# A mixture-of-experts layer up to its first expert job: normalization scaled on ScalarE, the first shared group inside the head, routing by two maxima, and ranks by one accumulated count

**Trace summary.** How to read it: one execution, slowest core, us unless ns; L and a number is a source line. 1 busy time by engine, 2 the same in 40 slices (tenths; PEclk the granted TensorE clock), 3 DMA queues, 4 the chain that set the end, 5 groups by cost and what they waited for, 6 DMA issues and landing times. The chain is left out here.

```text
span 1327.6 us, 22312 instructions
## 1 busy us (share of the span) xinstructions
PE 1127.0 (85%) x7009; PEld 1010.4 (76%) x7009; DVE 928.0 (70%) x1847; ACT 675.1 (51%) x1124; POOL 525.5 (40%) x530
## 2 busy tenths in 40 slices
PE   4899799999995389989989988769997999999930
PEld 4888699888995267777777777668986998889930
DVE  5799756665563677987987976777995666666517
ACT  3353366666672155455555456333443666666610
POOL 3200336766763333243243232232004377777520
PEclk9599899999998599999999999956998999999975
DMA  6100236566661300000000000031003465666529
GB/s 226 64 1 17 74 123 201 190 189 195 201 187 64 128 32 33 32 0 32 32 0 32 0 1 1 1 114 46 1 16 92 142 201 190 193 202 190 171 73 351
DMA packets 88136, 133.90 MB, mean 101 GB/s; under 512 B 9060, under 2 KB 57096, under 8 KB 88072
## 3 DMA queue, kind: packets, MB, share of 16 engines
q1 hardware_dynamic: 68256, 87.84, 20.1%
q0 software_dynamic: 14976, 40.91, 9.7%
q10 hardware_dynamic: 4840, 4.36, 1.0%
HBM read 100.05 MB, written 33.03 MB: 100 GB/s over the span
## 5 line engine op out<-in xcount | busy, mean ns | idle before, releaser
L371 POOL DMA_INDIRECT ffn_rows_in<-xn_rows,slot_tokens x156 | 176.3, 1130 | 255.5 <-issue 246.7
L873 PE MATMUL ffn_out_ps<-ffn_w_hi,ffn_h_hi 128*128 128x256 f32 x880 | 254.0, 289 | 7.8 <-DVE ffn_w_lo L243 7.7
L873 PE MATMUL ffn_out_ps<-ffn_w_lo,ffn_h_hi 128*128 128x256 f32 x880 | 250.1, 284 | 0.0
L873 PE MATMUL ffn_out_ps<-ffn_w_hi,ffn_h_lo 128*128 128x256 f32 x880 | 250.0, 284 | 0.0
L379 POOL DMA_INDIRECT slot_y<-ffn_rows_out,slot_outs x156 | 166.2, 1066 | 155.6 <-DVE ffn_rows_out L596 117.2
L491 ACT ACTIVATE ffn_h_hi<-ffn_h 128x512 fp32r<-128x512 f32 (+1 forms) x248 | 139.5, 585 | 126.7 <-PE ffn_out_ps L873 126.6
L565 DVE TENSOR_TENSOR ffn_h_lo<-ffn_h,ffn_h_hi 128x512 fp32r<-128x512 f32 (+1 forms) x248 | 148.1, 627 | 74.0 <-ACT ffn_h_hi L491 73.5
L873 PEld LDWEIGHTS ffn_out_ps<-ffn_w_hi,ffn_h_hi 128*128 128x128 f32 x880 | 169.9, 193 | 11.0 <-DVE ffn_w_lo L243 8.7
L873 PEld LDWEIGHTS ffn_out_ps<-ffn_w_lo,ffn_h_hi 128*128 128x128 f32 x880 | 170.1, 193 | 0.6
L873 PEld LDWEIGHTS ffn_out_ps<-ffn_w_hi,ffn_h_lo 128*128 128x128 f32 x880 | 169.9, 193 | 0.0
L482 ACT ACTIVATE ffn_h<-ffn_hid_ps,job_b 128x512 f32<-128x512 f32 (+1 forms) x184 | 112.2, 622 | 84.9 <-PE ffn_hid_ps L860 72.6
(11 more groups left out here) (285 smaller groups left out, 2667.6 us busy)
## 6 DMA issues: line engine op xcount, KB each, us to landing
ffn_w_in<-in_rw SPq DMA_DIRECT2D x92, 512.0 KB, 3.6
xn_rows<-ffn_early SPq DMA_DIRECT2D x16, 512.0 KB, 2.9
attn_expert_out<-slot_y SPq DMA_DIRECT2D x8, 1024.0 KB, 5.6
ffn_combine_got<-slot_y SPq DMA_DIRECT2D x8, 1024.0 KB, 9.8
ffn_b_in<-in_rb SPq DMA_DIRECT2D x46, 128.0 KB, 4.0
x<-in_x SPq DMA_DIRECT2D x4, 1024.0 KB, 6.9
out_x<-x ACTq DMA_DIRECT2D x8, 512.0 KB, 9.1
ffn_rows_in<-xn_rows,slot_tokens POOLq DMA_INDIRECT x156, 3.4
```

What stands on the lines that cost most here:

```text
L371: pool.indirect_dma_start(rows_in[j.at][:, t, :], None, dram["xn_rows"], bass.IndirectOffsetOnAxis(ap=k.slot_tokens[:, j.cols + t:j.cols + ...
L873: last = pe.matmul(out_ps[:, t // 2, (t % 2) * D:(t % 2 + 1) * D], h[:, c, t * P:(t + 1) * P], w2[:, c, :], start=(c == 0 and n == 0 and t ...
```

**Timings so far.**

| | before |
|---|---|
| time, median of 3 runs | 1331.56 us (1330.09 to 1334.05) |
| the profiled execution | 1329.31 us |
| its span in the profile | 1327.6 us |
| TensorE busy | 1127.0 us (85%) |
| VectorE busy | 928.0 us (70%) |
| ScalarE busy | 675.1 us (51%) |
| GpSimd busy | 525.5 us (40%) |
| mean granted TensorE clock | 0.923 |
| second expert layer: first statistics start | 866.03 us |
| second expert layer: first matmul of the shared expert | 915.50 us |

**Task.**

```python
def _L0_ffn_ref(hidden, router_w, router_b, sw1, sb1, sw2, sb2, rw1, rb1, rw2, rb2):
    ...
    router_logits = flat @ router_w + router_b
    router_probs = jax.nn.softmax(router_logits, axis=-1)
    topk_probs, topk_idx = jax.lax.top_k(router_probs, TOP_K)
    weights = jnp.zeros_like(router_probs).at[jnp.arange(T)[:, None], topk_idx].add(topk_probs)
    sh = jax.nn.gelu(flat @ sw1 + sb1, approximate=False)
    shared_out = (sh @ sw2 + sb2) / N_SHARED
    h1 = jax.nn.gelu(jnp.einsum('td,edh->teh', flat, rw1) + rb1[None], approximate=False)
    expert_out = jnp.einsum('teh,ehd->ted', h1, rw2) + rb2[None]
    mixed = jnp.einsum('ted,te->td', expert_out, weights)
    return (shared_out + mixed).reshape(b, s, d)
x = L0_attn_x
x = x + 0.5 * _L0_ffn_ref(_layernorm(x, axis=-1), ...)
x = x + _L0_attn_ref(_layernorm(x, axis=-1), ...)
x = x + 0.5 * _L0_ffn_ref(_layernorm(x, axis=-1), ...)
```

**Change tried.** Both expert layers change up to their jobs:

- The rows are scaled by ScalarE (a scale and a shift for each token), no longer by VectorE; GpSimd works out the shift. One power-and-shift routine runs for each group, and the split of the shared weights is placed inside that sequence.
- The transposes go into one pair of PSUM banks (two pairs before), the high part is rounded straight from PSUM, and the low part is subtracted from PSUM.
- The router product uses the high and low parts with the router's weights split in two, and runs one group behind the transposes.
- The first product of shared group 0 runs after the third router product; its Gelu on ScalarE is placed one group later.
- The hidden layer cycles over 3 PSUM banks instead of 4; the bank that this frees holds logits, ranks and slot lists.
- The two chosen experts are found by two maxima instead of comparing all pairs of experts; the rank of each pair and the experts' totals come from 33 accumulated bf16 matmuls instead of 2 matmuls and a prefix sum on VectorE.
- The four steps that name slots come one shared group earlier each at the end, the slot lists ahead of the table of jobs and their experts.
- Half the shared expert's second bias is added to x between jobs, one group at a time, and no longer before each shared group's sum.

```diff
+            dve.wait_ge(small_in, 80)
+            dve.tensor_copy(k.router_parts[:, :, 0, :], k.router_w[:, :, :]).then_inc(router_split, 1)
+            dve.wait_ge(router_split, 1)
+            dve.tensor_tensor(k.router_parts[:, :, 1, :], k.router_w[:, :, :], k.router_parts[:, :, 0, :].bitcast(F32), ALU.subtract)
...
-        HB = 4
+        HB = 3
...
+        logit_ps = route_ps[:, :].rearrange("p (t n e) -> p t n e", n=2, e=E)
+        rank_ps = route_ps[:, 0:TE].rearrange("p (t e) -> p t e", e=E)
+        tokens = route_ps[:, TE:TE + E]
+        found_ps = route_ps[:, TE + E:TE + E + 2 * COLS]
...
-            def rsqrt(g, p):
+            def rsqrt(g):
+                p = g % 2
+                if g > 1:
+                    pool.wait_ge(xn_done, g - 1)
                 wait_apart(pool, k, agg_done, g + 1)
                 pool.tensor_scalar(var_eps[:, p, :], mean_var[:, p, :, 1], EPS, None, ALU.add).then_inc(eps_done, 1)
-                pool.wait_ge(eps_done, g + 1)
+                pool.tensor_scalar(shift[:, p, :], mean_var[:, p, :, 0], -1.0, None, ALU.mult).then_inc(eps_done, 1)
+                pool.wait_ge(eps_done, 2 * g + 1)
                 pool.tensor_tensor(rstd[:, p, :], var_eps[:, p, :], k.neg_half[:, 0:GT], ALU.pow).then_inc(rstd_done, 1)
...
+                pool.wait_ge(eps_done, 2 * g + 2)
+                pool.wait_ge(rstd_done, g + 1)
+                pool.tensor_tensor(shift[:, p, :], shift[:, p, :], rstd[:, p, :], ALU.mult).then_inc(shift_done, 1)
+
+            for g in range(G):
+                rsqrt(g)
+                if g == 2:
+                    w.w1_low(pool, 0)
+                if g == 4:
+                    w.w2_low(pool, 0)
...
+            def scale(g):
+
+                p = g % 2
+                if g > 1:
+                    act.wait_ge(x_turned, g - 1)
+                    act.wait_ge(kept[p], 16 * (g // 2))
+                act.wait_ge(shift_done, g + 1)
+                for t in range(GT):
+                    last = act.activation(xn[p][:, t, :], k.x[:, GT * g + t, :], ACT.Identity, scale=rstd[:, p, t:t + 1],
+                                          bias=shift[:, p, t:t + 1])
+                last.then_inc(xn_done, 1)
+
+            def x_high(g):
                 act.wait_ge(x_turned, g + 1)
-                if reuse:
-                    act.wait_ge(logits_done, g - 1)
...
+                act.activation(k.xT_hi[:, :, g * GN:(g + 1) * GN], turn_ps[:, :, :], ACT.Copy).then_inc(hi_done, 1)
...
-            hidden(shared_bias, 0, False)
-            high(0, False)
-            with act.Fori(1, G - 1) as g:
-                hidden(shared_bias, g, True)
+            scale(0)
+            for g in range(G):
+                if g < G - 1:
+                    scale(g + 1)
+                x_high(g)
+                if g == 1:
+                    w.w1_high(act, 0)
+                if g == 2:
+                    w.w2_high(act, 0)
+                if g == 3:
+                    hidden(shared_bias, 0, 0, False)
+                if g == 4:
+                    high(0, False)
+            act.wait_ge(exp_in, 1)
+            act.activation(probs[:, :, :], probs[:, :, :], ACT.Exp).then_inc(exp_out, 1)
+            for g in range(1, G - 1):
+                hidden(shared_bias, g, g, True)
...
-            def x_low(g, p):
+            def x_low(g):
                 dve.wait_ge(hi_done, g + 1)
-                at = bass.ds(g * GN, GN)
-                dve.tensor_tensor(k.xT_lo[:, :, at], xT32[p][:, :, :], k.xT_hi[:, :, at].bitcast(F32),
+                at = slice(g * GN, (g + 1) * GN)
+                dve.tensor_tensor(k.xT_lo[:, :, at], turn_ps[:, :, :], k.xT_hi[:, :, at].bitcast(F32),
                                   ALU.subtract).then_inc(lo_done, 1)
-
...
+                dve.wait_ge(out_taken, GT * g + GT)
                 xg = k.x[:, bass.ds(GT * g, GT), :]
-                dve.tensor_tensor(xg, xg, k.half_sb2[:, :].unsqueeze(1).to_broadcast([P, GT, D]), ALU.add).then_inc(based, 1)
+                dve.tensor_tensor(xg, xg, k.half_sb2[:, :].unsqueeze(1).to_broadcast([P, GT, D]), ALU.add)
...
+            for g in range(G):
+                if k.ffns == 1 and g % 2 == 0:
+                    dve.wait_ge(k.x_in[g // 2], 16)
+                statistics(g)
+                aggregate(g)
+                if g > 1:
+                    x_low(g - 2)
+            x_low(G - 2)
+            x_low(G - 1)
+            low(0)
...
+            link(dve.tensor_tensor(logits[:, :, :], logit_ps[:, :, 0, :], by_expert(k.router_b[:, :]), ALU.add))
+            link(dve.tensor_tensor(logits[:, :, :], logits[:, :, :], logit_ps[:, :, 1, :], ALU.add))
+
+            def highest(out, of, n):
+
+                link(dve.tensor_reduce(top[:, n, :], of[:, :, :], AX_X, ALU.max))
+                if n == 0:
+                    dve.tensor_tensor(probs[:, :, :], of[:, :, :], by_token(top[:, n, :]), ALU.subtract).then_inc(exp_in, 1)
+                link(dve.tensor_tensor(tie[:, :, :], of[:, :, :], by_token(top[:, n, :]), ALU.is_equal))
+                link(dve.tensor_tensor(tie[:, :, :], tie[:, :, :], by_expert(k.descending[:, :]), ALU.mult))
+                link(dve.tensor_reduce(which[:, n, :], tie[:, :, :], AX_X, ALU.max))
+                link(dve.tensor_tensor(out[:, :, :], by_expert(k.descending[:, :]), by_token(which[:, n, :]), ALU.is_equal))
+
+            highest(best, logits, 0)
+            link(dve.scalar_tensor_tensor(out=rest[:, :, :], in0=best[:, :, :], scalar=OUT_OF_REACH, in1=logits[:, :, :],
+                                          op0=ALU.mult, op1=ALU.add))
+            highest(next_best, rest, 1)
+            dve.tensor_tensor(chosen[:, :, :], best[:, :, :], next_best[:, :, :], ALU.add).then_inc(chosen_done, 1)
...
-            link(dve.tensor_copy(tiles_sum[:, 0, :, :], per_tile))
...
+            link(dve.tensor_tensor(picked[:, 0, :, :], rank_ps, by_tile(pair_limit[:, :]), ALU.is_ge))
+            dve.tensor_tensor(slot[:, :, :], rank_ps, by_tile(pair_slot[:, :]), ALU.add)
...
-            shared(2)
-            name_slots(0)
-            shared(3)
-            name_slots(1)
-            shared(4)
+            for n in range(CHUNKS):
+                name_slots(n)
+                if n == CHUNKS - 1:
...
+                    link(dve.tensor_reduce(k.pair_gate[:, :, :], picked[:, :, :, :], AX_X, ALU.add))
+                shared(n + 2)
+            dve.wait_ge(chunk_found, CHUNKS)
+            link(dve.tensor_copy(found[:, :, :], found_ps.rearrange("p (v c) -> p v c", v=2)))
...
+            link(dve.tensor_copy(pair_int[:, :], pair_row[:, :]))
...
-            name_slots(2)
...
-            base(G - 2)
+            shared(G - 2)
...
-            base(G - 1)
...
@@ -806,6 +781,8 @@
                 job(j)
                 w.w2_low(dve, j.number + 1)
                 take(j.ahead(-1), True)
+                if j.at == 0:
+                    base(j.cycle)
...
+            base(0)
...
                 pe.wait_ge(xn_done, g + 1)
-                if reuse:
-                    pe.wait_ge(copied, g - 1)
+                if g:
+                    pe.wait_ge(lo_done, g)
...
+
+                pe.wait_ge(lo_done, g + 1)
+                for t in range(GT * g, GT * (g + 1)):
                     for kd in range(KD):
-                        last = pe.matmul(turn_ps[:, 0, bass.ds((GT * g + t) * E, E)], xT32[p][:, kd, t * P:(t + 1) * P],
-                                         k.router_w[:, kd, :], start=(kd == 0), stop=(kd == KD - 1))
+                        toks = slice(t * P, (t + 1) * P)
+                        pe.matmul(logit_ps[:, t, :, :].rearrange("p n e -> p (n e)"), k.xT_hi[:, kd, toks],
+                                  k.router_parts[:, kd, :, :].rearrange("p n e -> p (n e)"), start=(kd == 0), stop=False,
+                                  skip_group_check=True)
+                        last = pe.matmul(logit_ps[:, t, 0, :], k.xT_lo[:, kd, toks], k.router_parts[:, kd, 0, :],
+                                         start=False, stop=(kd == KD - 1), skip_group_check=True)
...
+            def first(xs, i, at, start, width=GN):

                 for c in range(KH):
-                    if not start:
+                    if not start or c >= HB:
                         pe.wait_ge(gelu_done, KH * i + c + 1 - HB)
...
-            first(group(0), 0, True)
-
...
+                first(group(g), g, g, g == 0)
+
+            def count():
+
+                pe.wait_ge(chosen_done, 1)
+                pe.matmul(route_ps[:, 0:TE], k.earlier[:, :], chosen[:, :, :].rearrange("p t e -> p (t e)"),
+                          start=True, stop=False, skip_group_check=True)
+                for ahead in range(1, TILES + 1):
+                    last = pe.matmul(route_ps[:, ahead * E:TE + E], k.ones_b[:, :],
+                                     chosen[:, 0:TILES + 1 - ahead, :].rearrange("p t e -> p (t e)"),
```

(94 more changed lines are left out.)

176 lines of the change are left out of this document (42 added, 134 removed).

**Outcome.** The kernel needs nearly the same time, 0.34% more.

| | before | with the change |
|---|---|---|
| time, median (range) of 10 runs | 1332.14 us (1329.73 to 1334.51) | 1337.21 us (1334.95 to 1338.11) |
| ratio to before, 95% interval | | 1.0034 (1.0024 to 1.0044) |
| span in the profile | 1327.6 us | 1334.9 us |
| TensorE busy | 1127.0 us | 1134.4 us |
| VectorE busy | 928.0 us | 890.1 us |

The change made the kernel slower by about 5 us (0.34%), with VectorE relieved by 38 us of work.

What follows compares the result with a forecast made beforehand. It took TensorE's chain to set the pace, VectorE's relief giving little by itself. Per layer, 6 us in the head, the 5.2 us gather wait and 3 us of clock, less 1.5, made 12; 24 for both gave 1308 us, range 1290 to 1323.

Steps and rivals of the forecast that it cites:

- 6 us gained in the head: Head of each expert layer: with the first shared product inside, about as long as before, an estimated gain of 6 us.
- 5.2 us of wait for the gather: End of the shared stage: slot lists one shared group earlier hide the gather behind shared work, so the 5.2 us wait goes.
- 3 us of the slow clock behind it: Behind the gather, each layer: an estimated 3 us more gained with the clock that drops after that wait.
- a wait at the count: At the count, each layer: about 1.5 us given back, since the count has less work ahead of it.
- now fills gaps there and leaves the later stage: Head: the first shared product, about 6.5 us, fills TensorE's gaps there and no longer takes time in the later stage.
- names both and gives them no price: Head: ScalarE's scaling goes ahead of the rounding, and GpSimd's weight split delays a group's power; listed as counter-effects without sizes.
- the way to the other side: Head: half clock throughout lengthens it by over 15 us, hidden banks stall the jobs, 1345 us; chance of slower 0.07.

**Why the prediction was wrong.**

The forecast was 1308 us, 24 us below the kernel before. Measured were 1337.2 us, 5 us above it. For each layer the forecast added up 6 us gained in the head (the normalization, transposes and router, now with the first shared product inside), 5.2 us of wait for the gather and 3 us of the slow clock behind it, less 1.5 us for a wait at the count; that is 12.7, which it took as 12.

**The main cause is where the first product of the first shared group was put.** With this product back behind the head, and the second product of the same group with it back behind the count, all other parts of the change in place, the kernel takes 1321.1 us: 11.6 us less than before, and 16 us less than with the whole change. The placement costs what the rest of the change brings, and 5 us more.

**The step that failed is that the first shared product "now fills gaps there and leaves the later stage".** From this, and from the scaling taken off VectorE, the forecast took a gain of 6 us for each layer; head and product together became 4.4 and 3.2 us longer. There was little to fill. Without the product, TensorE works through a group of the head, transposes and router product, in 5.03 us at half clock and goes straight to the next; inside the head the product takes 8.0 to 8.1 us, behind it 7.2 to 8.0. Head and product together are the same length either way within 1.2 us (56.2 and 54.0 us inside, 55.1 and 53.8 behind; 51.9 and 50.8 before the change).

**What it took from the later stage was cover.** VectorE needs 20.3 us from the count to the first named slots, 2.3 of them waiting for ScalarE's rounding of a shared group. In the changed kernel, this is how it ends (timeline; start, us, engine, and the wait in brackets):

```profile
953.89 0.23 DVE L697 CAST ffn_slot_part<-ffn_slot_int 128x128 f32<-128x128 uint32 x1
...
954.15 2.29 DVE L706 TENSOR_TENSOR ffn_lane_is<-lane_numbers,ffn_slot_part 128x2048 bf16<-128x2048 f32 x1
...
956.36 1.45 DVE L708 TENSOR_TENSOR ffn_col_is<-col_numbers,ffn_slot_part 128x1248 bf16<-128x1248 f32 x1
...
957.85 0.55 DVE L710 TENSOR_SCALAR ffn_col_is<-ffn_col_is,in_tile 128x1248 bf16<-128x1248 bf16 x1
958.43 1.46 DVE L711 TENSOR_TENSOR ffn_col_is<-ffn_col_is,tile_numbers 128x1248 bf16<-128x1248 bf16 x1
...
959.95 0.24 PE L899 MATMUL ffn_route_ps<-ffn_col_is,ffn_lane_is 128*128 128x156 bf16 x1 [3.61 <-DVE ffn_col_is L711]
```

TensorE had one product less to set against this. The first product of the group had gone into the head, and so its second product had to cover the choice of experts on VectorE ahead of the count (VectorE was done 0.7 us before that product was) and no longer the way to the slot list. TensorE stood for 3.61 us ahead of the first slot list. The clock fell with it: the next product took 7.3 us in place of 5.7. And right behind the head, the second product of the group met the half clock and took 7.7 us; it takes 5.9 where first products stand before it. With both products back the wait is 1.2 us and the two slow products are normal: 86.5 us for the shared stage (from the head's end to the first job's transposes), not 92.4, in both layers. The placement is not alone in this: before the change six products stood between the count and the first slot list; the slot lists, named one group earlier, took two of them away and the placement a third. With the product still in the head and only the first slot list moved one shared group later, the kernel took 1328.7 us, 8.5 us less than changed. The forecast had priced this at 1.5 us, "a wait at the count", and looked at the count, where TensorE did not wait, and not at the slot list behind it.

**The rest of the head's miss is not the product's place.** Even with the product behind it, head and product were 3.2 and 3.1 us longer than before the change, where a gain of 6 was forecast. One term is named by an experiment. ScalarE takes its work in a fixed order, scaling of the next group first, rounding of this one second, and the scaling needs a power from GpSimd that stood behind 2.4 us of weight splitting. The forecast names both and gives them no price. With the split behind all powers (and the product behind the head), the kernel took 1313.9 us instead of 1321.1; the heads took 2.5 and 3.1 us less, and 1.6 us came from a job's product that ran at the full clock. Also, four scalings of 256 columns take ScalarE 2.07 us, where VectorE took 1.38: the work did not only move.

**The half clock was named as the way to the other side, and it holds the head, but it is not what made the change slower.** From 880 to 920 us the kernel before had 0.53 to 0.59, and the changed one 0.50 to 0.67. With the product behind the head TensorE was busy for 20.00 of 20 us from 900 to 920, at 0.50. Six thrown-away matmuls of 512 columns in each group brought that stretch to 1.00 and a group from 5.03 to 4.06 us, and the kernel from 1321.1 to 1313.9 us. So relieving VectorE could not shorten the head by much; TensorE at 1.2 GHz was next. That is shown in the second layer; the first layer's head did not gain from the added matmuls (56.4 against 55.1 us). The Trainium skill, page "TensorE: Matmul & The Clock Gate", section "What's actually happening", says that the gate has two levels, 1.2 and 2.4 GHz, and sets them by how busy the engine has been recently. The two levels are those of the traces here (0.50 and 1.00). By the profile's busy share the second part does not agree: 20.00 of 20 us busy went with 0.50.

**What was right.** The gather is hidden: TensorE waited 5.2 and 5.4 us for the first gathered rows before, and no longer does. The forecast gave it that and 3 us more for the clock; the clock's part was 0.8 and 1.4 us in the first two jobs, where the first job's first product still took 7.3 us. Two waits for VectorE that the forecast had not counted went too, 0.3 and 1.4 us ahead of the count and 1.8 us ahead of the third slot list. The bias additions between jobs cost next to nothing: from the second job's first product to the third's it is 11.65 us before and 11.66 after, in the second layer. From there to the end of the kernel it is 281.5 us before, 283.6 with the change, and 281.5 again with the product behind the head and the bias additions still in place; why the jobs took 2.1 us more in the changed kernel stays open.

**The sum.** The head with its product is 4.4 us longer in the first layer and 3.2 in the second, where a gain was forecast. The shared stage is 0.4 us longer and 0.6 shorter. In the second layer 8.4 us of waits went there (gather, count and third slot list), and 8.2 us came: 3.6 at the first slot list, 3.4 in the two slow products, and 1.2 because the count takes 2.3 us of matmuls in place of 1.1. The first two jobs save 0.8 and 1.4 us. Together that is plus 5.2 us in the two layers' starts, against plus 5.1 us in the medians; against the forecast, some 20 us are missing in the heads and some 11 behind them. Undoing the two placements, product and split, gives 1313.9 us, 6 us above the forecast. That rest is the head, which even so is no shorter than before (52.6 and 50.7 against 51.9 and 50.8 us), where 12 us had been expected from it in all; behind the head this kernel gains more than was forecast (7.9 and 9.4 us a layer against 6.7). That it comes within 6 us of the forecast is therefore no proof of the forecast's sum.

**What to carry to other kernels.**

Before moving an instruction block into an earlier stage, list what it hides where it stands: here one product of 5.7 to 5.9 us was the cover of a serial chain on another engine, and taking it away cost a wait, and then the clock. Follow such a chain to the last thing that it feeds on the busy engine, not to the first. And on engines that work in order, price every insertion by what stands behind it: 2.4 us on GpSimd in the middle of a sequence reached TensorE two engines later as 2.7 to 3.3 us.

**What the hardware showed that was not expected.**

- TensorE kept the half clock through long stretches in which the profile has it busy without a break: transposes of 128x128 and router matmuls of 8 and 16 columns, 900 to 920 us, 20.00 of 20 us, at 0.50. It rose in the first wide product behind them. Six matmuls of 512 columns a group raised it, in the second head from the second group on, in the first head for good only in the fifth, and the run-to-run scatter of the changed kernel grew with them from 3 to 19 us (ten executions each).
- After 2.52 us of waiting behind the fourth router product, TensorE of the changed kernel fell back to the half clock (router product of a group: 1.93 us ahead of the wait, 3.54 behind it) and stayed there for the rest of the head.
- The granted clock in the profile's rows can miss a change: in the first head of the kernel with the product behind, the rows from 40 to 60 us say 1.00, while a group's router product takes 3.55 us there, as in the second head, whose rows say 0.50. The row of the first head (its columns as in the stretches above):

```profile
40.00:60.00 20.00, 20.00 (x97) 20.00 (x97) 8.14 (x21) 10.32 (x16) 3.46 (x9) 1.00 0.23 80
```
